# A new SBUF layout for an attention tower, and split matrices loaded in one transfer per part

**Trace summary.** One profiled execution on the slowest core, in us unless ns is written; L12 is line 12 of the kernel. 1 busy time (PEld: TensorE's weight loads), 2 busy tenths in 40 slices (PEclk: granted clock), 3 DMA queues, 4 the chain that ended last, 5 costly groups with the idle time before them and its releaser, 6 DMA issues. The chain is left out here.

```text
span 2953.9 us, 37961 instructions
## 1 busy us (share of the span) xinstructions
PE 2866.1 (97%) x14416; PEld 2320.3 (79%) x14416; DVE 1201.8 (41%) x1212; ACT 932.3 (32%) x1266; POOL 920.9 (31%) x634
## 2 busy tenths in 40 slices
PE   8999999999999999999989999999999999899897
PEld 6888888788888888877867777888878878678775
DVE  4232246643232302123212223333335539797835
ACT  2000011100122202111115656555543235555722
POOL 5555555575455454465632000000004100100000
PEclk9999999999999999999999999999999999999998
DMA  5222224432345424467761111111069855756311
GB/s 190 69 77 67 71 75 160 161 109 75 101 156 177 171 89 157 171 270 279 293 242 22 57 57 57 57 57 57 29 175 326 296 217 201 257 210 227 114 47 64
DMA packets 162158, 419.95 MB, mean 142 GB/s; under 512 B 16433, under 2 KB 54321, under 8 KB 145586
## 3 DMA queue, kind: packets, MB, share of 16 engines
q1 hardware_dynamic: 133314, 284.85, 29.5%
q10 hardware_dynamic: 24304, 121.65, 10.3%
q0 software_dynamic: 4480, 12.65, 1.3%
HBM read 277.52 MB, written 141.56 MB: 142 GB/s over the span
## 5 line engine op out<-in xcount | busy, mean ns | idle before, releaser
L419 PE MATMUL ps<-mov_hi,w_hi 128*128 128x512 f32 x2176 | 679.5, 394 | 20.3 <-DVE mov_lo L578 13.3
L419 PE MATMUL ps<-mov_lo,w_hi 128*128 128x512 f32 x2176 | 676.2, 392 | 0.0
L419 PE MATMUL ps<-mov_hi,w_lo 128*128 128x512 f32 x2176 | 674.4, 391 | 0.0
L395 POOL TENSOR_TENSOR w_hi<-w_stage,zeros 128x512 fp32r<-128x512 f32 x272 | 395.6, 1454 | 651.9 <-PE ps L419 394.7
L419 PEld LDWEIGHTS ps<-mov_hi,w_hi 128*128 128x128 f32 x2176 | 407.9, 188 | 115.3 <-issue 12.1
L419 PEld LDWEIGHTS ps<-mov_lo,w_hi 128*128 128x128 f32 x2176 | 409.2, 188 | 90.2
L419 PEld LDWEIGHTS ps<-mov_hi,w_lo 128*128 128x128 f32 x2176 | 409.0, 188 | 90.4
L398 POOL TENSOR_TENSOR w_lo<-w_stage,w_hi 128x512 fp32r<-128x512 f32 x272 | 441.7, 1624 | 21.3
L469 ACT ACTIVATE out_sb<-ps,bias_cols 128x1024 f32<-128x1024 f32 x68 | 75.9, 1117 | 1058.0 <-PE ps L419 1058.0
L1619 PE MATMUL ri_banks<-int_hi,a_parts 128*128 128x512 f32 x1024 | 328.8, 401 | 14.8 <-DMA a_parts<-attn_scratch 5.8
L1619 PEld LDWEIGHTS ri_banks<-int_hi,a_parts 128*128 128x128 f32 x1024 | 195.2, 191 | 66.0 <-DMA a_parts<-attn_scratch 8.1
(11 more groups left out here) (194 smaller groups left out, 3516.0 us busy)
## 6 DMA issues: line engine op xcount, KB each, us to landing
w_stage<-in_w_enc SPq DMA_DIRECT2D x272, 256.0 KB, 2.8
a_parts<-attn_scratch SPq DMA_DIRECT2D x64, 1024.0 KB, 4.8
u_scratch<-out_sb ACTq DMA_DIRECT2D x68, 512.0 KB, 2.6
later_scratch<-later ACTq DMA_DIRECT2D x33, 1024.0 KB, 7.8
attn_scratch<-attn_sb ACTq DMA_DIRECT2D x32, 1024.0 KB, 7.8
load_sb<-in_later SPq DMA_DIRECT2D x33, 512.0 KB, 7.1
load_sb<-u_scratch SPq DMA_DIRECT2D x32, 512.0 KB, 5.0
h_scratch<-load_sb ACTq DMA_DIRECT2D x32, 512.0 KB, 4.9
```

Source lines behind the costliest of these rows:

```text
L395: pool.tensor_tensor(w[0][:, q, :], w_stage[:, q, :], zeros[:], ALU.add) \
L419: last = pe.matmul(ps[:, j, half * HALF:(half + 1) * HALF], w[wp][:, q, kk * P:(kk + 1) * P], mov[mp][:, k, half * HALF:(half + 1) * HALF] ...
```

**Starting point.**

| what | value |
|---|---|
| median of 3 runs | 2962.43 us (2961.12 to 2966.92) |
| the profiled execution's own time | 2955.71 us |
| its span | 2953.9 us |
| TensorE matmuls busy | 2866.1 us, 97% |
| DVE, ACT, POOL busy | 1201.8, 932.3, 920.9 us |
| TensorE idle for POOL `w_lo` (encoders) | 6.9 us, 7 times |
| TensorE idle for DMA `int_lo<-later_scratch` (measurement) | 5.1 us, once |
| DMA `post_lo<-later_scratch` in the chain that ended last | 8.19 us at 2810.39 |
| granted clock, 1500 to 1528 us | 1.00 |
| granted clock, 1528 to 1536, 1536 to 1545, 1545 to 1553 us | 0.71, 0.69, 0.71 |

**Computes.**

```python
sr = enc(er_W1, er_b1, er_g1, er_be1, er_W2, er_b2)      # (1024, 4, 512)
si = enc(ei_W1, ei_b1, ei_g1, ei_be1, ei_W2, ei_b2)
qr, qi = heads(sr @ Wq_r.T + bq_r), heads(si @ Wq_i.T + bq_i)
kr, ki = heads(sr @ Wk_r.T + bk_r), heads(si @ Wk_i.T + bk_i)
vr, vi = heads(sr @ Wv_r.T + bv_r), heads(si @ Wv_i.T + bv_i)
ar = qr.kr + qi.ki;  ai = qi.kr - qr.ki
w = softmax(sqrt(ar**2 + ai**2 + 1e-8) * HD**-0.5)
out_r, out_i = w @ vr, w @ vi
attn_r, attn_i = out_r @ Wo_r.T + bo_r, out_i @ Wo_i.T + bo_i
# interference of the four states, measurement, post layer, LayerNorm, GELU
h = relu(concat([z, r_x], 1) @ W_top1 + b_top1)
y = relu(h @ W_top2 + b_top2) @ W_top3
```

**Modification.** The SBUF tensors are put in another order. The encoders' moving operands stand first (they stood last), with the attention matrices on them in the order of their use, and gaps that kept tensors in step are gone. The output projection's and the last block's tensors are placed in two steps around the interference weights. A split matrix is loaded in two transfers of 1 MB (one per part) instead of four of 512 KB. The two matrices of v are loaded in the attention block, after the last slice of the imaginary state. In the encoders' last stretch SyncE asks for a weight tile one place earlier in its order. GpSimd waits for the attention output's stores before it loads interference weights, and for the projection's stores before its memsets in the last block.

```diff
 class AttentionBuffers:
-    PLACE = (4, 5, 2, 3, 0, 1)
-    FREED_BY = (0, 1, 2, 3, 0, 1)
+    EARLY_MATS = 4
...
+        self.mats = sb("qkv", [P, 6, 2, DK, D], F32R)
+        si = [sb(f"si_{part}", [P, DK, SETS, P], F32R) for part in ("hi", "lo")]
+        self.spread_t = sb("spread_t", [P, 2, 2, SETS, SUBS, TOKENS])
+        self.o_sb = sb("o_sb", [P, links.O_PLACES, N, P])
         self.v_sb = sb("v_sb", [P, SETS, HEADS, 2, HD])
...
-        sb("attention_gap", [P, 64])
-        self.mats = sb("qkv", [P, 6, 2, DK, D], F32R)
...
     def part(self, x, m):
-        return self.mats[:, self.PLACE[m], x]
+        return self.mats[:, m, x]
...
 def encoders_phase(nc, t, scr, att_ctx, att_consts, links):
+            mov = [buf("mov_hi", [P, KT, B], F32R), buf("mov_lo", [P, KT, B], F32R)]
             w_stage = buf("w_stage", [P, PIECES, KQ * P])
...
             zeros = buf("zeros", [P, KQ * P])
-            mov = [buf("mov_hi", [P, KT, B], F32R), buf("mov_lo", [P, KT, B], F32R)]
...
+            weights(2 * (EI2 + 1))
             with sp.Fori(EI2 + 1, END - 2) as i:
                 for j in range(2):
-                    weights(2 * i + j)
+                    weights(2 * i + j + 1)
                     for c in range(SPLIT_PLACES):
                         load_later(i, SPLIT_PLACES * j + c)
-            weights(2 * (END - 2))
+            weights(2 * (END - 2) + 1)
             for c in range(SPLIT_PLACES):
                 load_later(END - 2, c)
-            weights(2 * (END - 2) + 1)
             weights(2 * (END - 1))
...
             att.load_s(sp, scr, 0, 1, ks=range(DK - 1))
-            for m in range(6):
-                sp.wait_ge(piece_used, PIECES * (ALL_TILES - 1) + att.FREED_BY[m] + 1)
+            for m in range(att.EARLY_MATS):
+                sp.wait_ge(piece_used, PIECES * (ALL_TILES - 1) + m + 1)
                 att.load_mat(sp, scr, m)
...
 def attention_phase(nc, t, scr, consts, att, links, proj, used_sems):
             att.load_s(sp, scr, 0, 1, ks=range(DK - 1, DK))
+            for m in range(att.EARLY_MATS, 6):
+                att.load_mat(sp, scr, m)
...
-                pe.wait_ge(mat_loaded[m], 64)
+                pe.wait_ge(mat_loaded[m], 32)
...
 def load_later_matrix(eng, later, at, parts, done):
-    for h in range(2):
-        for x in range(2):
-            eng.dma_start(parts[x][:, KH * h:KH * (h + 1), :].rearrange("p k e -> p (k e)").bitcast(F32),
-                          later[at + h, :, x * SPLIT_WIDTH:(x + 1) * SPLIT_WIDTH]).then_inc(done, 16)
+    for x in range(2):
+        eng.dma_start(parts[x].rearrange("p (h k) e -> p h (k e)", k=KH).bitcast(F32),
+                      later[at:at + 2, :, x * SPLIT_WIDTH:(x + 1) * SPLIT_WIDTH]
+                      .rearrange("h p w -> p h w")).then_inc(done, 16)
...
 def output_projection_phase(nc, t, scr, int_w, consts, links, proj, finish):
         def _(pool):
-            pool.wait_ge(o_split, 1)
+            wait_attention_stored(pool)
...
 def interference_and_top_phase(nc, t, scr, strength, out, int_w, meas, links, finish):
         def _(pool):
+            wait_projection_stored(pool)
...
 def build(nc, t, out):
+        with ExitStack() as proj_ctx:
+            proj = ProjectionBuffers(proj_ctx, nc, links)
+        finish = FinishBuffers(whole, nc, links)
         int_w = InterferenceWeights(whole, nc)
         with ExitStack() as proj_ctx:
-            proj = ProjectionBuffers(proj_ctx, nc, links)
-            attention_phase(nc, t, scr, consts, att, links, proj, used_sems)
-        finish = FinishBuffers(whole, nc, links, int_w)
+            proj.place_rest(proj_ctx, nc)
+        finish.place_rest(whole, nc)
+        attention_phase(nc, t, scr, consts, att, links, proj, used_sems)
```

More of the change, by code:

```diff
@@ L103, in __init__ @@
         self.mag_eps = sb("mag_eps", [P, 1])
-        sb("attention_gap", [P, 64])
-        self.mats = sb("qkv", [P, 6, 2, DK, D], F32R)
-        si = [sb(f"si_{part}", [P, DK, SETS, P], F32R) for part in ("hi", "lo")]
-        self.spread_t = sb("spread_t", [P, 2, 2, SETS, SUBS, TOKENS])
-        self.o_sb = sb("o_sb", [P, links.O_PLACES, N, P])
         self.spread = sb("spread", [P, HEADS // 2, SETS, N, GR])
@@ L150, in __init__, with place_rest, sb @@
         self.links = links
-        sb("projection_gap", [P, (76864 + 2 * 16384 - 106496) // 4])
         self.o_stage = sb("o_stage", [P, 2, DK, NB])
-        o_r = sb("o_r", [P, 2, DK, NB], F32R)
+        self.o = [sb("o_r", [P, 2, DK, NB], F32R)]
         self.wo = sb("wo", [P, 2, 2, DK, D], F32R)
-        o_i = sb("o_i", [P, 2, DK, NB], F32R)
-        self.o = [o_r, o_i]
+    def place_rest(self, ctx, nc):
+        def sb(name, shape, dt=F32):
+            return ctx.enter_context(nc.sbuf_tensor(name, shape, dt))
+        self.o.append(sb("o_i", [P, 2, DK, NB], F32R))
         self.attn_sb = sb("attn_sb", [P, 2, 2, KH, NB], F32R)
@@ L860, in attend @@
                 for c in range(2):
-                    pe.wait_ge(mat_loaded[4 + c], 64)
+                    pe.wait_ge(mat_loaded[4 + c], 32)
                     for g in range(SETS):
@@ L1152, with __init__ @@
     CHUNKS = 4
-    def __init__(self, ctx, nc, links, int_w):
+    def __init__(self, ctx, nc, links):
         def sb(name, shape, dt=F32):
@@ L1158, in __init__, with unit_sb, place_rest, sb @@
         self.links = links
+        self.a = sb("a_parts", [P, self.CHUNKS, 2, KH, NB], F32R)
+        self.a_flat = self.a[:].rearrange("p s a k x -> p (s a k x)").bitcast(F32)
+        with ExitStack() as units:
+            def unit_sb(name, shape):
+                return units.enter_context(nc.sbuf_tensor(name, shape, F32))
+            self.unit = unit_sb("unit", [P, N, 2, EH])
+            self.sq = unit_sb("ri_squares", [P, N, 2, EH])
+            self.mag2 = unit_sb("mag2", [P, N, EH])
+            self.prod = unit_sb("prod", [P, len(PAIRS), 2, EH])
+        self.post_w = [sb(f"post_{part}", [P, DK, D], F32R) for part in ("hi", "lo")]
+        self.y = sb("y", [P, DK, B])
+    def place_rest(self, ctx, nc):
+        def sb(name, shape, dt=F32):
+            return ctx.enter_context(nc.sbuf_tensor(name, shape, dt))
+        self.ri = sb("ri", [P, 2, N, 2, EH])
+        self.unread = sb("unread", [P, 2 * D])
         self.sup = sb("sup", [P, 2, EH])
@@ L1169, in __init__ @@
         self.ident = sb("m_ident", [P, P])
[L1170 to L1174, removed]
-        self.averager = sb("top_averager", [P, P])
[L1176 to L1193, removed]
+        self.averager = sb("top_averager", [P, P])
+        self.zero = sb("zero", [P, N, EH], BF16)
+        with ExitStack() as pair_terms:
+            self.terms = pair_terms.enter_context(nc.sbuf_tensor("f_terms", [P, N - 1, N, EH], F32))
+        with ExitStack() as marks:
+            self.zeros = marks.enter_context(nc.sbuf_tensor("pair_zeros", [P, len(PAIRS), EH], BF16))[:]
         self.y_sum = sb("y_sum", [P, B])
@@ L1286, in _ @@
                 for c in range(2):
-                    pe.wait_ge(wo_loaded[c], 64)
+                    pe.wait_ge(wo_loaded[c], 32)
                     pe.wait_ge(o_split, 2 * tile + c + 1)
@@ L1736, in _ @@
             for m in range(2):
-                pe.wait_ge(mr_mi_loaded[m], 64)
+                pe.wait_ge(mr_mi_loaded[m], 32)
             for n in range(2):
@@ L1749, in _ @@
             turn(6)
-            pe.wait_ge(top_w_loaded[0], 64)
+            pe.wait_ge(top_w_loaded[0], 32)
             pe.wait_ge(amp_split, DK)
@@ L1772, in _ @@
             for m in (1, 2):
-                pe.wait_ge(top_w_loaded[m], 64 if m == 1 else 32)
+                pe.wait_ge(top_w_loaded[m], 32)
             top1(0, 0)
@@ L1910, in negate_mi @@
                 act.wait_ge(part_done, N * UNITS)
-                act.wait_ge(mr_mi_loaded[1], 64)
+                act.wait_ge(mr_mi_loaded[1], 32)
                 for x in meas.wts:
```

**Predicted.** TensorE, busy 97% of the span, was taken to bound the kernel, so only its idle time or matmul rate counted. The terms 10 + 1.5 + 1.5 + 1 = 14 us took 2962.4 to 2948 us, range 2934 to 2967.

**After the run.** Faster: a run takes 1.3% less time than it did.

The kernel after took 2921.93 us (median of four runs, 2919.57 to 2925.78), the kernel before 2961.77 us in the same comparison. The ratio is 0.9873 with a 95% interval of 0.9861 to 0.9885: 40 us less. The profiled execution of the kernel after took 2919.57 us, with a span of 2917.7 us (before: 2955.71 and 2953.9), so the two traces have 36.2 us of difference to explain.

The account below looks back on a forecast made before the run.

Parts of the forecast that it names:

- the way to a slower kernel: Encoders' 6528 matmuls: going from 392 to 398 ns apiece would add 39 us, net 2987; slower by over 0.2%: chance 0.14.
- The stop between encoders and attention: TensorE's way from encoders into attention: block ends about 4 us earlier, slice split at about 1541, 10 us off 1551.85.
- 1 to 2 us of clock: Between encoders and attention: a shorter TensorE stop may give back 1 to 2 us of the clock, at 0.69 to 0.71.
- Weight tiles asked for earlier: Encoders: weights asked for a tile ahead of later splits, where TensorE stood 6.9 us for low parts; 1 to 2 us.
- Fewer issues before the measurement and post matrices: Ahead of the measurement and post matrices: fewer transfer issues gain 1 us.
- GpSimd's later starts: GpSimd's later start in two blocks lies under TensorE's work: 0 us.

**Why the prediction was wrong.**

**The step that failed: the sum took the matmul rate as unchanged, and named a changed rate only as the way to a slower kernel.** The forecast was 2948 us (2934 to 2967) from waits alone. It had the rows with medians of 389, 392 and 398 ns for one shape before it, and read them as a danger of 39 us. It did not ask what the fast pairs had in common, nor what the new layout made of it. The answer was in the two layouts. With the kernel before padded by 448 bytes in four places, so that moving and stationary operands lie a multiple of 256 bytes apart, and nothing else changed, it took 2936.46 us instead of 2959.97: 23.5 us. That is the main cause of the 40 us measured. The other way round, the new kernel with 64 bytes of padding between these operands took 2963.79 us, and none of its gain was left. What lets the distance act on the rate is open; the runs show only that it does.

The rates from all traces agree on one rule. The table gives the mean from one matmul's start to the next at full-size products (gaps over 300 ns left out), by the place of the moving minus that of the stationary operand modulo 256 bytes:

| distance mod 256 | ns from start to start | seen in |
|---|---|---|
| 0 | 226.7 to 228.2 | all encoder, q/k, projection and interference products of the new kernel, of the new one displaced by 256, of the old one displaced by 448; si in the old one; groups of over 1000 all at 226.7 to 226.9 |
| 64 | 228.9 to 230.0 | encoders and sr's value products in the old kernel; sr in the new one displaced by 64 |
| 128 | 232.6 to 232.9 | encoders, sr and interference of the old one displaced by 64; encoders and sr of the new one displaced by 128 |
| 192 | 233.3 to 233.5 | sr and interference of the old kernel; encoders and sr's value products of the new one displaced by 64 |

**How the rate adds up.** From old to new the encoders gain 2.1 ns on each of 6528 matmuls, 14 us. Interference gains 6.5 ns on each of 1536, 10 us (of which its stretch kept 7.3), and sr's products 6 ns on each of 768, 5 us. Of these 29 us padding alone brought 23.5. The rest went into stops in the encoders. In the old kernel the clock was never lowered there. In the padded one TensorE's short waits for GpSimd's weight parts near 502 and 594 us (2.2 and 2.1 us) were each followed by 3.4 us at 1.2 instead of 2.4 GHz. What the encoders lose in gaps of over 300 ns between two starts, low clock included, rose from 25.2 to 30.6 us. A faster TensorE catching up with what GpSimd splits for it would explain such stops, but that was not tested. The old order is not needed for them: the new kernel with 256 bytes of padding has the same two stops with the low clock behind them, and 28.6 us in such gaps, where the new kernel itself has 22.6.

**The stop between encoders and attention: right in mechanism and too large.** The forecast took 10 us off the first product with si, because its last slice lay behind v's 4 MB and eight issues: some 4 us from an earlier end of the block, so an earlier issue of the slice, and some 6 from a shorter transfer. Measured from the encoders' end the gain was 7.5 us (24.0 to 16.5), and with v's loads moved and nothing else the kernel took 2949.74 instead of 2957.99 us. The block did end 5 us sooner, and from the slice's issue to its rounding it was 4.8 instead of 13.4 us, 8.6 less. But counted from the encoders' end the slice was issued no sooner: after 10.4 us, against 9.1 before. It had another releaser behind the queue, as it needs the last encoder tile to be stored to DRAM. The kernel before shows this already, in the list of waits of SyncE's queue for 1525 to 1545 us, so an earlier end of the block could by itself bring at most 2.1 us:

```profile
SPq L746 <- DMA u_scratch<-out_sb: 2.1, 1, 2.1
```

The new kernel has, for 1505 to 1530 us:

```profile
SPq L748 <- DMA u_scratch<-out_sb: 8.4, 1, 8.4
```

The slice was issued at 1521.68, 9.2 us after that store's issue (7.9 before), with the matrices keeping the DMA engines full. The forecast gave back 1 to 2 us of clock here. The traces give about 0.4: TensorE worked at 1.2 instead of 2.4 GHz for 9.5 us around the stop before, and for 8.8 after.

**Weight tiles asked for earlier: forecast 1 to 2 us, nearer 6 by the traces.** By the traces (not by a run of its own) the reason is in GpSimd's wait for weight transfers between 1230 and 1500 us. In the kernel before the list of waits has:

```profile
POOL w_hi L395 <- DMA w_stage<-in_w_enc: 100.3, 10, 16.5
...
PEld ps L419 <- POOL w_lo L398: 6.1, 7, 1.5
PE ps L419 <- POOL w_lo L398: 3.0, 4, 1.1
```

and in the kernel after, for the same stretch:

```profile
POOL w_hi L397 <- PE ps L421: 122.9, 48, 2.8
```

GpSimd now waits only for TensorE. In the old order the request for a weight tile stood in SyncE's queue behind transfers for the later splits, and those waited for VectorE. SyncE's list of waits for the same stretch, first the kernel before, then the kernel after:

```profile
SPq L354 <- DVE later L673: 155.2, 30, 23.0
```

```profile
SPq L356 <- DVE later L675: 21.6, 30, 1.1
```

In those 270 us, five windows added up, the old kernel has 1165 matmuls, the padded old one 1175 and the new one 1200. The 25 that padding does not bring are worth 5.7 us at 227 ns each. The forecast counted TensorE's listed waits for low parts, 6.9 us in the whole kernel, and expected a part of them back. TensorE's weight loads had waits of their own in this stretch, 6.1 us, which it did not count.

**Fewer issues before the measurement and post matrices: forecast 1 us.** From the first measurement matmul to the end 1.4 us were gained, part of it rate. In the new kernel the wait for the measurement matrices is gone from the list, and one of the same 5.1 us for VectorE stands in its place. GpSimd's later starts cost nothing, as forecast: the projection stage kept its length (178.5 and 178.4 us).

In sum, padding the old layout gives 23.5 us and loading v late 8.2. With the 5.7 us that the traces give the weight order these make 37 of the 40 measured. The single run of the new kernel with 256 bytes of padding, taken beside the padded old one, was only 10.3 us faster than it, not 14, so some 3 us either way stay open. The forecast had the second of these terms and a part of the third.

**What to carry to other kernels.**

When one shape of matmul shows different medians in one profile, list the places of its two operands and compare pairs before weighing any wait: here 2 to 7 ns per matmul were worth more than the 15.4 us that TensorE stood between encoders and attention. For products like these (float32r, 128x512, a weight load for each) keep stationary and moving operands a multiple of 256 bytes apart, and check it again after each new tensor or gap. Behind a queue that is made shorter stands the next releaser; look it up in the trace (here a store of 9 us) before crediting the whole wait.

**What the runs showed of the hardware.**

- A float32r matmul of 128x512 with its weight load starts every 227 ns when its two operands' places differ by a multiple of 256 bytes, and every 229, 233 and 233 ns at 64, 128 and 192 bytes, moving minus stationary. The order matters: plus 64 costs 2 ns, minus 64 costs 6.5. Other distances than multiples of 64 bytes were not tried. Why, the traces do not show; that weight load and moving read meet in SBUF is a guess. The Trainium skill, page "TensorE: Matmul & The Clock Gate", section "Step-by-step: what each phase is for", says that loading the next tile's weights does not take read bandwidth from the running matmul, as the two have ports of their own. If the rate hung on nothing else, padding would not change it. It does, with 443 against 430 matmuls in 100 us for 64 bytes in the new kernel, and the measurement decides; no run shows whether it is the weight load that slows the matmul.
- The effect does not depend on the region. The same tensors 448 bytes further on, in the old order, reach the same 443 in 100 us as in the new order.
- In the encoders waits of 2.2 and 2.1 us (the old kernel padded by 448 bytes) and one of 1.9 us (the new kernel, near 545 us) were each followed by 3.4 us at 1.2 GHz. The old kernel's waits of 1.1, 1.6 and 1.3 us at these places left the clock at 2.4 GHz, but so did one of 2.0 us near 551 us in the old kernel with v's loads late: the length of a wait alone does not tell. The window around that place, first the new kernel, then the old one with v late (its clock at 1.00):

```profile
530.00:600.00 70.00, 66.59 (x285) 0.98 0.48 164
```

```profile
530.00:600.00 70.00, 66.88 (x291) 1.00 0.47 160
```
